# Unit 0's gates over three turns, one spread on another engine, and the order of a few steps

**Profiler page.** One profiled execution on the slowest core, in us unless ns is written; L12 is line 12 of the kernel. 1 busy time (PEld: TensorE's weight loads), 2 busy tenths in 40 slices (PEclk: granted clock), 3 DMA queues, 4 the chain that ended last, 5 costly groups with the idle time before them and its releaser, 6 DMA issues.

```text
span 141.7 us, 4807 instructions; the slowest of 8 cores (136.7 to 141.7 us)
## 1 busy us (share of the span) xinstructions
PE 125.8 (89%) x1971; PEld 91.8 (65%) x1971; DVE 102.4 (72%) x257; ACT 58.8 (41%) x130; POOL 87.6 (62%) x109
## 2 busy tenths in 40 slices
PE   6989999987999999998882999999998999999630
PEld 2343456565776677766761787778976989888420
DVE  6335998886999779985699452485598448769971
ACT  3315455524455555569341135237934312231101
POOL 8933688677795699896993550066536525585231
PEclk9999999999999999999999559999999999999997
DMA  3801635642012222311000080034322403334102
GB/s 108 191 17 24 137 68 113 133 95 61 13 55 60 60 60 36 91 22 41 5 5 0 9 145 8 5 75 145 77 74 79 153 25 123 97 128 111 37 0 74
DMA packets 12888, 9.77 MB, mean 69 GB/s; under 512 B 6578, under 2 KB 10420, under 8 KB 12868
## 3 DMA queue, kind: packets, MB, share of 16 engines
q1 hardware_dynamic: 12292, 9.22, 25.7%
q10 hardware_dynamic: 576, 0.26, 0.8%
HBM read 7.77 MB, written 0.56 MB: 59 GB/s over the span
## 4 chain that ended last, share of the span: by engine, by line
PE 59%; DVE 21%; issue 9%; POOL 5%; ACT 4%; POOLq 1%; DVEq 0%; ACTq 0%
PE bank_b L541 18%; PE bank_a L541 12%; PE bank_kv L541 12%; PE bank_o L541 11%; DVE rowmax L1038 3%; PE bank_m L541 2%; DVE qbd_bf L1169 2%; DVE gated L1157 2%; PE bank_kv L579 2%; POOL qbd_bf L489 2%; DVE better L1138 2%; DVE rden L1044 1%; POOL maxmask L449 1%; DVE kt_lo L1009 1%; DVE kvs L1020 1%
## 5 line engine op out<-in xcount | busy, mean ns | idle before, releaser
L449 POOL TENSOR_TENSOR maxmask<-rowmax,mask 128x512 bf16<-128x512 f32 x28 | 28.7, 1045 | 13.7 <-PE bank_b L541 7.2
L489 POOL TENSOR_TENSOR qbd_bf<-qbd_bf,gate_b 128x512 f32<-128x512 f32 x15 | 19.8, 1321 | 24.6 <-ACT qbd_bf L924 24.5
L881 ACT ACTIVATE probs<-bank_b 128x512 f32<-128x512 f32 x32 | 17.4, 596 | 14.3 <-PE bank_b L541 14.3
L1038 DVE TENSOR_REDUCE rowmax<-bank_a 128x4 f32<-128x512 f32 x32 | 20.5, 681 | 2.8 <-PE bank_a L541 2.5
L924 ACT ACTIVATE qbd_bf<-gated 128x512 f32<-128x512 f32 x16 | 10.1, 630 | 24.4 <-DVE gated L1157 24.3
L541 PE MATMUL bank_b<-qbd_hl,kt_hi 32*128 32x256 f32 x128 | 16.9, 343 | 0.8 <-issue 0.4
L541 PEld LDWEIGHTS bank_kv<-w_sb,qbd_bf 128*128 128x128 f32 x108 | 14.3, 191 | 3.9 <-DVE qbd_bf L1169 2.9
L541 PE MATMUL bank_kv<-w_sb,qbd_bf 128*128 128x128 f32 x108 | 15.5, 279 | 1.3 <-DVE qbd_bf L1169 1.2
L541 PEld LDWEIGHTS bank_b<-qbd_hl,kt_hi 32*128 32x128 f32 x128 | 10.2, 194 | 5.9 <-issue 2.8
L1044 DVE RECIPROCAL rden<-bank_o 128x64 f32<-128x64 f32 x16 | 8.8, 549 | 5.4 <-PE bank_o L541 5.4
L541 PE MATMUL bank_a<-q_hl,w_hi 128*128 128x512 f32 x36 | 12.0, 414 | 0.0
(11 more groups left out here) (151 smaller groups left out, 289.0 us busy)
## 6 DMA issues: line engine op xcount, KB each, us to landing
gate_b<-gate_dram SPq DMA_DIRECT2D x16, 256.0 KB, 3.2
gate_b<-in_w SPq DMA_DIRECT2D x6, 192.0 KB, 3.4
qbd_hl<-q_hl SPq DMA_DIRECT2D x8, 112.0 KB, 2.3
w_sb<-in_w SPq DMA_DIRECT2D x3, 192.0 KB, 2.7
xt_sb<-in_x_t SPq DMA_DIRECT2D x2, 256.0 KB, 4.9
xn_sb<-in_x SPq DMA_DIRECT2D x2, 256.0 KB, 5.8
table<-in_consts SPq DMA_DIRECT2D x1, 386.0 KB, 6.0
out_y<-xn_sb SPq DMA_DIRECT2D x3, 128.0 KB, 1.8
```

Source lines behind the costliest of these rows:

```text
L449: pool.tensor_tensor(maxmask[:, i % 2, g], rowmax[:, i % 2, g].unsqueeze(2).to_broadcast([P, PAIRS, P]), mask_of(s, k).unsqueeze(1).to_bro ...
L489: pool.tensor_tensor(silu_g[:, n % 2, :], silu_g[:, n % 2, :], gate_of(n), ALU.mult).then_inc(scaled_ready, 1)
L881: act.activation(probs[:, i % 2, PER_BANK * g:PER_BANK * (g + 1)].rearrange("p h q -> p (h q)"), bank_b[g][:], ACT.Exp, scale=SCALE).then_ ...
L1038: dve.tensor_reduce(rowmax[:, i % 2, g], bank_a[g][:].rearrange("p (a j) -> p a j", a=PAIRS), AX_X, ALU.max).then_inc(max_ready, 1)
```

**Timings so far.**

- time, median of 3 runs: 144.46 us (143.24 to 144.75)
- profiled execution: 143.5 us; span of its slowest core 141.7 us
- spans of the 8 cores: 136.7 to 141.7 us
- TensorE busy: 125.8 us, 89%
- VectorE busy: 102.4 us, 72%
- GpSimd busy: 87.6 us, 62%
- ScalarE busy: 58.8 us, 41%
- chain that ended last: TensorE 59%, VectorE 21%, issue 9%, GpSimd 5%, ScalarE 4%

**Reference program.**

```python
# x: 16 sequences x 512 tokens x 128. Attention with 16 heads of 8, over 64 chosen keys per query
q, k, v = heads(x @ Wq.T + bq), heads(x @ Wk.T + bk), heads(x @ Wv.T + bv)
key_scores = x @ Wks + bks
idx = top_k(where(causal, key_scores, -inf), 64)      # per query
probs = softmax(q . k[idx] / sqrt(8))
x = layernorm(x + (probs . v[idx]) @ Wo.T + bo)
# experts: 8 routed (the best 2 of each token), 1 shared
scores = softmax(x @ gate_w.T); top, sel = top_k(scores, 2)
y = shared(x) + sum over e in sel: expert_e(x * top_e)
# expert_e(a) = (silu(a @ w1[e]) * (a @ w3[e])) @ w2[e]
out = layernorm(x + y)
```

**Patch.** Start: ScalarE copies the weights of Q before the bias of Q, and spreads the upper part of Q of the first block of each sequence (four small activations, in place of one VectorE multiplication); VectorE takes the second sequence's candidates ahead of the first one's lower keys; TensorE has one filler product more. Gates of unit 0: logits go from inside turn 13 to its end and into another bank; the comparison of pairs and all that follows go from turn 13 to turns 14 and 15, in three pieces on VectorE; one residual moves by a turn, and so does the lower part of x. Experts: the transposes of unit 1's gates come after the product down of that step, and the g product of the last expert comes ahead of the u product of the one before.

```diff
         SCALED_BY_DVE = (N_UP - 1,)
-        WARM = (8, 1, 3, 4, 3)
+        WARM = (8, 1, 3, 4, 3, 1)
         def wait(eng, s, count):
...
             return bank_kv[0] if u == 0 else bank_m
         def logit_bank(u):
-            return turned_bank(u)
+            return bank_kv[1] if u == 0 else bank_m
         def banks_of(n):
...
                 if i == 11:
                     inverse_deviation(0, 0, mv_ready, UT, var_done, rstd_ready)
                     shift1(0)
-                if i == 13:
+                if i == 14:
                     gates_compare(0)
                 if i < TURNS:
                     max_less_mask(i)
...
                     w, of = W_PIECES[i - W_LO_AT]
                     pool.wait_ge(w_hi_ready, i - W_LO_AT + 1)
                     pool.tensor_tensor(w_lo[:, w, of, :], w_in[:, w, of, :], w_hi[:, w, of, :], ALU.subtract).then_inc(w_lo_ready, 1)
-                if i == 13:
+                if i == 14:
                     lower_x(0)
             for n in range(N_UP):
                 if n == 2:
...
             def gate_logits(u):
                 if u == 0:
                     pe.wait_ge(x1t_ready, u + 1)
+                    pe.wait_ge(mask_ready, nth(SEQS - 1, NCAND))
                 else:
                     use_bank_m(lsub_ready, u + 1)
                 pe.wait_ge(weights_in, 16)
...
             pe.wait_ge(wkvs_ready, 1)
             project(0, 1)
             turn_bq()
+            stay(bank_a[0], WARM[5])
             pe.wait_ge(wq_ready, 1)
             queries(0)
             pe.wait_ge(table_in, 16)
...
                     turn(s1, k1 + 2)
                 def between():
-                    if i == 13:
-                        gate_logits(0)
                     if k < NCAND:
                         count(s, k + 1)
                     pe.wait_ge(tiles_done, HALVES + 2 * HALVES * i if i < TURNS else 2 * HALVES * TURNS)
...
                     stay(bank_o, WARM[4])
                 if i == 12:
                     turn_x1(0)
-                if i == 14:
+                if i == 13:
+                    gate_logits(0)
+                if i == 15:
                     turn_gates(0)
                 if i >= 2:
                     values(i - 2)
...
             up(1, 1)
             down(0)
             project_out(1, TILES - 1)
-            for n in range(2, N_UP):
+            for n in range(2, N_UP - 1):
                 up(n, 0)
                 if n == 4:
                     turn_x1(1)
-                if n == 7:
-                    turn_gates(1)
                 if n > 2:
                     down(n - 2)
                 if n == 4:
                     gate_logits(1)
+                if n == 7:
+                    turn_gates(1)
+                if n == N_UP - 2:
+                    up(N_UP - 1, 0)
                 up(n, 1)
+            down(N_UP - 3)
+            up(N_UP - 1, 1)
             down(N_UP - 2)
             down(N_UP - 1)
...
             act.wait_ge(bias_done, 1)
             act.activation(in_rows(bias_all[:, 0:C]), by_head_dim(bank_b[1][:, 0:C]), ACT.Copy).then_inc(bias_ready, 1)
             act.activation(bias_all[:, C:KVS], bank_b[1][:, C:KVS], ACT.Copy).then_inc(bias_ready, 1)
+            act.wait_ge(wq_in, 16)
+            act.activation(in_rows(wq_sb[:]), by_head_dim(wq_in_sb[:]), ACT.Copy).then_inc(wq_ready, 1)
             act.wait_ge(bq_done, 1)
             act.activation(bq_sb[:], bank_b[0][:, 0:1], ACT.Copy).then_inc(bq_ready, 1)
-            act.wait_ge(wq_in, 16)
-            act.activation(in_rows(wq_sb[:]), by_head_dim(wq_in_sb[:]), ACT.Copy).then_inc(wq_ready, 1)
             def rough_queries(s):
                 act.wait_ge(q_done, s + 1)
...
                     act.wait_ge(g_done, n + 1)
                 wait(act, hid_ready, n - 1)
                 act.activation(silu_g[:, n % 2], gated[:, n % 2] if n % NE else banks_of(n)[0][:], ACT.Silu).then_inc(silu_done, 1)
+
+            def spread_hi(s):
+
+                act.wait_ge(table_in, 16)
+                act.wait_ge(q_ready, s + 1)
+                for h in range(SLOTS):
+                    last = act.activation(qbd_hl[:, s, 0, 0, h, :], q_hl[:, s, 0, 0, :], ACT.Copy, scale=tables["head"][:, h:h + 1])
+                last.then_inc(qhi_ready, 1)
             rough_queries(0)
             keys(0, 1)
...
                 if i == 1:
                     keys(0, 2)
                 if i == 0:
+                    spread_hi(0)
                     rough_queries(1)
                     keys(1, 1)
                     queries(1)
-                if i == 13:
+                if i == 14:
                     exp_gates(0)
                 for g in range(HALVES):
                     if i >= 1:
                         exps(i - 1, g)
+                if i == 1:
+                    spread_hi(1)
                 if i == 11:
                     norm1(0)
                 if i == 12:
                     copy_x1t(0)
-                if i == 14:
+                if i == 15:
                     copy_gates(0)
                 if 0 <= i - W_HI_AT < len(W_PIECES):
                     w, of = W_PIECES[i - W_HI_AT]
...
                 dve.wait_ge(q_bf_ready, s + 1)
                 spread(q_bf[:, s, 0:FIRST * QB].rearrange("p (k q) -> p k q", q=QB), qbd_bf[:, s, 0:FIRST], qbf_ready)
-            def spread_hi(s):
-                spread(q_hl[:, s, 0:FIRST, 0], qbd_hl[:, s, 0:FIRST, 0], qhi_ready)
-
             def split_q(s):
                 dve.wait_ge(q_ready, s + 1)
...
                 ins.then_inc(gate_step, 1)
                 dve.wait_ge(gate_step, GATE_STEPS * u + at_)
-            def gates_rank(u):
+            def gates_better(u):
                 if u == 0:
                     dve.wait_ge(ahead_ready, 1)
...
                     other, own = lexp[:].unsqueeze(2).to_broadcast(over_ee), lexp[:].unsqueeze(3).to_broadcast(over_ee)
                     dve.tensor_tensor(ahead_by[:], other, own, ALU.subtract).then_inc(ahead_ready, 1)
                     dve.wait_ge(ahead_ready, u + 1)
-                gate_chain(u, dve.tensor_tensor(better[:].rearrange("p t e f -> p t (e f)"), ahead_by[:].rearrange("p t e f -> p t (e f)"),
-                                                tables["tie_at"].unsqueeze(1).to_broadcast([P, UT, EXPERTS ** 2]), ALU.is_gt), 2)
-                gate_chain(u, dve.tensor_reduce(rank8[:], better[:], AX_X, ALU.add), 3)
+                dve.tensor_tensor(better[:].rearrange("p t e f -> p t (e f)"), ahead_by[:].rearrange("p t e f -> p t (e f)"),
+                                  tables["tie_at"].unsqueeze(1).to_broadcast([P, UT, EXPERTS ** 2]), ALU.is_gt).then_inc(gate_step, 1)
+
+            def gates_rank(u):
+                dve.wait_ge(gate_step, GATE_STEPS * u + 2)
+                dve.tensor_reduce(rank8[:], better[:], AX_X, ALU.add).then_inc(gate_step, 1)
             def gates_weigh(u):
+                dve.wait_ge(gate_step, GATE_STEPS * u + 3)
                 gate_chain(u, dve.tensor_reduce(lsum[:], lexp[:], AX_X, ALU.add), 4)
                 gate_chain(u, dve.reciprocal(linv[:], lsum[:]), 5)
                 gate_chain(u, dve.scalar_tensor_tensor(picked[:], rank8[:], 1.5, lexp[:], ALU.is_lt, ALU.mult), 6)
...
                     normalise(i - 3)
                 if i in (2, 3):
                     weigh(i - 2)
-                if i == 13:
-                    gates_shift(0)
+                if i == 14:
+                    gates_better(0)
+                if i == 15:
+                    gates_weigh(0)
                 if i < TURNS:
                     maxima(i)
-                if i == 13:
+                if i == 14:
                     gates_rank(0)
-                    gates_weigh(0)
                 if i == 0:
+                    candidates(1, 1)
                     split_keys(0, 1)
-                    spread_hi(0)
-                    candidates(1, 1)
                     spread_bf(1)
                     ranks(1, 1)
                     split_keys(1, 1)
...
                     candidates(s, k + 2)
                 if i == 0:
                     split_q(1)
-                    spread_hi(1)
-                if 3 <= i <= TURNS and turn_of(i - 3)[1] % 2 == 1:
+                if 3 <= i <= TURNS and i != 14 and turn_of(i - 3)[1] % 2 == 1:
                     residual(turn_of(i - 3)[0], turn_of(i - 3)[1] // 2)
                     tile_moments(turn_of(i - 3)[0], turn_of(i - 3)[1] // 2)
+                if i == 15:
+                    residual(1, TILES - 2)
+                    tile_moments(1, TILES - 2)
+                if i == 13:
+                    gates_shift(0)
             hidden(0)
             normalise(TURNS - 1)
             gate_up(1)
...
                 if n == 3:
                     gates_shift(1)
                 if n == 4:
+                    gates_better(1)
                     gates_rank(1)
                 if n == 6:
                     lower_x(1)
```

**Predicted.** A hand-off each turn (TensorE logits, VectorE maxima, GpSimd mask) paces the kernel. Gains of 3.6 us for gates, 1.1 for start, 0.5 and 0.3 for experts sum to 5.5, trimmed to 5.1: 139.4 us, between 137.2 and 142.2.

**Outcome.** Change in run time: -3.3%.

The changed kernel takes 139.57 us (median of 4 runs, 138.59 to 141.03) against 143.98 us before: ratio 0.967, interval 0.958 to 0.976. On a second chip it took 140.12 against 143.45 us, ratio 0.981, interval 0.970 to 0.992. The profiled execution took 141.03 us, since its slowest core, 7, had one stretch at half clock, 34 to 38 us, that no other core had; the other seven spans are 133.9 to 135.9 us, and before they were 136.7 to 141.7 us.

A forecast was written before the change was run, and what follows sets the result against it.

The forecast's parts named there:

- The main cause: VectorE's unit 0 gate chain in one piece idles TensorE 3.16 us and its clock falls; moving it saves 3.6 us.
- The step on how it works: VectorE's unit 0 gate chain: cut into three pieces over three turns, beside maxima that TensorE has other work to cover.
- The waits it foresaw: TensorE's idle time shrinks to one short wait: comparison still ahead of turn 14's maxima, weights ahead of turn 15's.
- The three turns: Turns from 13 on: about 4.1, 4.4 and 4.4 us in place of 16.46, 3.6 us less.
- The start: VectorE loses two spreads while ScalarE is idle; with the reordering and earlier Q weights, 1.1 us gained.
- The experts' order: Unit 0's experts: a product ahead of unit 1's gate transposes hides about 0.5 us; 0.3 us added for the last experts.
- that move: Last experts, the g product moved ahead: 0.3 us gained, an estimate.

**Why the prediction was right, and where its sum was not.**

**The main cause, and it was named.** Before, VectorE worked out unit 0's ranks and weights in one chain in turn 13, then a residual, and only then the normalisation that TensorE needed in turn 14. TensorE idled 3.16 us, and the granted clock then fell to half for 3.4 to 13.6 us on every core. The change takes this wait away: with unit 0's gates moved alone, the mean core span (the mean over the spans of the eight cores) fell from 139.4 to 135.9 us, 3.5 us; the prediction counted 3.6 us for this term. The whole change brings 139.57 against 143.98 us, and on a second chip 140.12 against 143.45.

**Wait or clock: both.** With 14 filler products in the idle time, and the wait left as it was, the stretch from the twelfth row maxima to the first silu (ScalarE's activation of the first expert step) came to 24.9 to 25.0 us on all cores, from 26.2 to 30.0 (median 26.7) before; the changed kernel has 23.1 to 23.2. So about 1.8 us of the median core's 3.5 were clock and 1.7 were waiting. On the worst core the clock was 5 us. The fillers alone took the kernel to 141.28 us, as far as the moved gates alone did (141.59 us), against 143.43 us. Of the Trainium skill, the page "TensorE: Matmul & The Clock Gate", section "HAM oscillation — how this bites in real kernels", tells of a kernel whose waits for transfers send TensorE's clock back, so that what follows starts slow. The trace agrees in kind, with a wait for VectorE: 0.58 us for logits that took 0.38 before the gap.

**The step on how it works was wrong.** The prediction held that cutting the chain into three pieces over three turns is what helps. With the chain in one piece, but in turn 14, the stretch is 23.0 us and the mean core span 135.6 us, against 23.2 and 135.7 with the three pieces. What helps is the place. In turn 14 TensorE's next product behind its masks is the one with wo_sb, which reads the attention that VectorE normalises behind the chain. Turn 15 has no such product: by the program it comes only in every other pair of turns, and with the chain in one piece TensorE ran it at 72.14 and next at 84.64 us. Besides, a turn later the residual is out of the way (0.75 us), the chain takes 3.33 instead of 4.07 us, with less of GpSimd's work beside it, and TensorE has the transposes of the gates to do before the next product that needs the normalisation. Which of these weighs most was not separated.

**The waits it foresaw are small.** The prediction expected one short wait; there are two of 0.66 us, behind the comparison ahead of the maxima of turn 14 and behind the weights ahead of those of turn 15. The three turns took 12.02 us, where 12.9 had been counted. So on core 7, from which the 16.46 us before were read, they won 4.4 us and not 3.6; that core had 6.8 us of half clock, and the median core less. That the 3.6 us meet the mean core's 3.5 so well is in part luck.

**The start was mis-sized: 1.1 us counted, 0.3 to 0.5 us found.** With the changes at the start alone (upper Q spread by ScalarE, Q's weights before its bias, candidates ahead of lower keys, one filler) the kernel took 143.70 against 143.43 us, ratio 0.997 (0.991 to 1.002), with the mean core 0.3 us better; with them taken out of the changed kernel the mean core was 0.5 us slower (136.2 against 135.7 us). VectorE reached the first row maxima 0.6 us earlier on average, a figure little over twice its standard error. By the fifth maxima 0.7 us was lost again, 18.6 us on instead of 17.9. The steps between the five are 5.36, 4.22, 4.74 and 3.61 us before (core 5) and 4.85, 4.68, 5.48 and 3.61 us after (core 0): 0.5 us won, then 0.5 and 0.7 lost. The first loss follows a wait of TensorE, 0.87 to 0.89 us, that only kernels with the start's changes have, where the second sequence's upper Q was put behind ScalarE's exponentials. After, core 0:

```profile
19.20 1.08 ACT L937 ACTIVATE qbd_hl<-q_hl,table 128x64 fp32r<-128x64 f32 x4
...
20.31 0.30 ACT L878 ACTIVATE kt_bf<-bank_m 128x128 bf16<-128x128 f32 x1
...
20.91 0.38 PE L541 MATMUL bank_b<-qbd_hl,kt_hi 32*128 32x256 f32 x2 [0.88 <-ACT kt_bf L878]
...
25.03 0.27 ACT L878 ACTIVATE kt_bf<-bank_m 128x128 bf16<-128x128 f32 x1
...
25.26 0.45 POOL L438 TENSOR_SCALAR perm<-table,wins 128x64 f32<-128x64 f32 x1
...
25.82 0.29 DVE L1023 TENSOR_TENSOR kt_lo<-bank_m,kt_hi 128x128 fp32r<-128x128 f32 x1 [1.14 <-ACT kt_bf L878]
```

Before, core 5, whose first maxima came at 11.1 us: the spread was on VectorE, and the product did not wait:

```profile
16.12 0.41 DVE L989 TENSOR_TENSOR qbd_hl<-q_hl,table 128x256 fp32r<-128x256 f32 x1
...
18.75 0.38 PE L541 MATMUL bank_b<-qbd_hl,kt_hi 32*128 32x256 f32 x2
```

The releaser shown, kt_bf, is the last event before the product, not what the program has it wait for: that is the spread Q, which ends at 20.28 us, and no row explains the 0.63 us from there to 20.91. In the second loss kt_lo starts 0.52 us after its input is there, behind a GpSimd operation, where before it started 0.10 us after. The prediction priced the VectorE time taken away and never asked when ScalarE would get to the second spread. That the spread is what costs here is read from the trace and the program; no run put it back alone. Why the first maxima come earlier, the filler or the earlier Q weights, was not separated either.

**The experts' order had the wrong sign: 0.8 us counted, a loss found.** Changed alone it gave 143.94 against 143.43 us, ratio 1.005 (1.001 to 1.009), and 0.4 us more for the mean core; taken out of the full change it gave 139.15 against 140.12 us, and 134.8 against 135.7 us for the mean core. The prediction put the product down ahead of the gates' transposes to fill a wait, but forgot VectorE's order: the product needs a hidden tile that VectorE makes only after the gates. Chain of waits after, core 7:

```profile
103.94 0.03 DVE gate L1165
...
104.05 0.69 DVE qbd_bf L1187
...
104.78 1.16 PE bank_kv L541 x8
105.94 0.44 PE bank_m L719 x4
```

Before, the transposes ran while VectorE made that tile; now the product waits for it and the transposes come on top. On core 7, from the start of VectorE's gate product to TensorE's next product up, it was 1.75 us before (106.69 to 108.44) and is 2.19 us after (103.94 to 106.13). The two parts of this order can be told apart by the silus of core 0: with the experts' order changed alone, the sixth to the ninth lie 8.61 us apart instead of 8.29, round the transposes, while the last two steps, where the last expert's g product moved, stay at 2.96 and 2.70 us. So that move, for which the prediction added 0.3 us, brought nothing; from the last silu to the end it is 9.1 to 9.2 us either way.

**So the total was right partly by luck.** The terms were 3.6 + 1.1 + 0.8 us = 5.5, trimmed to 5.1. Found on the mean core were 3.5 for the gates, 0.3 to 0.5 for the start, and 0.4 to 0.9 lost to the experts, about 3.3 us; the whole change took the mean core from 138.8 to 135.7 us, 3.1 us. The slowest core gained 4.4 us in one comparison and 3.3 in the other, against 5.1 forecast. The forecast of 139.4 us started from 144.46 us, the median then known, and before has measured 143.98 and 143.45 us since, so part of the error in the gain was made up by the starting point.

**What to carry to other kernels.**

When a side computation sits in a pipelined loop, look first at what stands behind it on its engine in that turn and which engine needs that at once, and move it to a turn where the next engine has other work; cutting it up is a second thought. Price an idle gap of TensorE with the slower clock that follows: filling the gap with products nobody needs is a cheap test of it, and was worth half of the mean core's gain here (1.6 of 3.5 us). Before changing an engine's order or handing work over, check that the other engine reaches what the moved instruction needs by then.

**What was not expected of the hardware.**

- A gap of a given size does not always bring the half clock. With the gates' part alone, four of eight cores fell to half at 76 to 79 us, the other four did not; the gaps are the same on all, two of about 0.7 us each. With the full change no core fell there in either profile. Over all profiles that have the gates in three pieces, it was 6 cores of 16 without the start's changes and 1 of 24 with them. What decides it was not found. It is part of why the slowest core gained 1.8 us where the mean core gained 3.5: core 7, the slowest, was one of the four, and its stretch took 1.5 us more than on a core that kept its clock.
- At the start, cores of one run differ by 3.4 us for the same program: first maxima at 10.7 us on one core and 14.1 us on another before, with the first 257-column product at 0.60 us on the one and 1.06 us on the other. The granted clock reads 1.00 on both cores there, so that a slower clock on the one is inferred from such durations (2.08 and 1.12 us for the two products of Q) and shown by no clock row.
- Two small VectorE operations took about 1.2 us where they met GpSimd's 128x512 subtraction: the gate product took 1.19 us beside it and 0.19 us clear of it, the pick 1.25 and 0.23 us. Of the Trainium skill, the page "GPSIMD Engine Reference", section "2. Architecture", has GpSimd's memory port shared with VectorE; the trace agrees in kind, by these numbers. There is also kt_lo, whose input was there at 25.30 us and which started at 25.82, after GpSimd's 0.45 us operation of 25.26; that the shared port is the cause there is not shown.
